# One core, graph layer and gated attention: narrow products in two stretches, a PSUM bank shared, query products of two heads in 32-row tiles

### Which function is being tuned?

```python
h = jnp.einsum('bnf,fu->bnu', x, W_msg)
msg_sum = jnp.einsum('bij,biu->bju', a, h)
...
sx = jnp.einsum('bsh,ndh->bnsd', x, hl_w) + hl_b[None, :, None, :]
q = jnp.einsum('bnsd,neod->bneso', sx, wq)
k = jnp.einsum('bnsd,nod->bnso', sx, wk)
v = jnp.einsum('bnsd,nod->bnso', sx, wv)
scores = jnp.einsum('bnesd,bntd->bnest', q, k) * d ** 0.5 + causal
att = jax.nn.softmax(scores, axis=-1)
qkv = jnp.einsum('bnest,bntd->bnesd', att, v)
...
gs = jax.nn.softmax(jnp.einsum('bnsf,nef->bnse', out, gate_w) + gate_b[None, :, None, :], axis=-1)
mixed = jnp.einsum('bnsed,bnse->bnsd', out.reshape(b, nh, s, ne, d), gs)
```

### What does the change do?

The table of slots is written anew. In `values` the first of the four row chunks moves from slot 6 to slot 11, beside the second; the use "L" moves from slots 7 to slot 0, behind the third and fourth chunk (slot 16 is slot 0 of the next step), and "LT" to slots 2 to 4. The bank O becomes the third bank of SH, and takes small products between the reading of a head's outputs and the next head's first chunk. The query products of heads 0 and 1 are done together in k = 2, those of heads 2 and 3 in k = 3, each pair in two row tiles of 32 and in two banks, with weights that are no longer padded with zeros; qhi, qlo and the DRAM scratch get a place for each head.

```diff
 TAIL_LAG = 3
-LOOK = 2
 X2_RING, MIX_RING = 8, 4
...
-AV_SLOT = [6, 11, 16, 16]
+AV_SLOT = [11, 11, 16, 16]
...
 USES = [
-    ("mT", 0, 0, 1), ("q", 0, 1, 0), ("nat0", 0, 1, 1), ("nat1", 0, 3, 1), ("xnT", 0, 7, 0), ("L", 0, 7, 1),
-    ("LT", 0, 9, 0), ("hu0", 0, 10, 1), ("hu1", 0, 15, 0),
-    ("mT", 1, 0, 1), ("q", 1, 2, 0), ("msg0", 1, 2, 1), ("msg1", 1, 2, 0), ("nat0", 1, 5, 1), ("nat1", 1, 6, 1),
-    ("L", 1, 7, 0), ("fxT", 1, 9, 1), ("LT", 1, 9, 0), ("fxT_b", 1, 9, 0), ("h1T", 1, 14, 1), ("h1T_b", 1, 15, 0),
-    ("xn2T", 2, 0, 0), ("h2", 2, 1, 1), ("sxT", 2, 3, 0), ("h2_b", 2, 3, 1), ("mT", 2, 4, 1), ("q", 2, 6, 0),
-    ("L", 2, 7, 1), ("nat0", 2, 8, 0), ("LT", 2, 8, 1), ("kT", 2, 10, 0), ("nat1", 2, 11, 1),
-    ("mT", 3, 1, 0), ("nat0", 3, 3, 1), ("q", 3, 4, 0), ("foT", 3, 7, 1), ("L", 3, 7, 0), ("foT_b", 3, 8, 1), ("v", 3, 9, 0), ("nat1", 3, 9, 1), ("sxn", 3, 11, 1), ("fg", 3, 13, 0),
-    ("LT", 3, 14, 0), ("fg_b", 3, 15, 1),
+    ("L", 0, 0, 0), ("mT", 0, 0, 1), ("nat0", 0, 2, 2), ("LT", 0, 3, 0), ("nat1", 0, 5, 1), ("xnT", 0, 7, 2),
+    ("hu0", 0, 10, 0), ("hu1", 0, 13, 1),
+    ("L", 1, 0, 0), ("mT", 1, 1, 1), ("msg0", 1, 2, 2), ("LT", 1, 3, 0), ("msg1", 1, 4, 1), ("nat0", 1, 5, 2), ("nat1", 1, 7, 0),
+    ("fxT", 1, 9, 1), ("fxT_b", 1, 9, 0), ("h1T", 1, 14, 1), ("h1T_b", 1, 15, 0),
+    ("L", 2, 0, 0), ("xn2T", 2, 0, 1), ("h2", 2, 1, 2), ("mT", 2, 2, 0), ("sxT", 2, 3, 1), ("h2_b", 2, 3, 1), ("LT", 2, 4, 2),
+    ("qa", 2, 6, 0), ("qb", 2, 6, 1), ("nat0", 2, 8, 2), ("kT", 2, 10, 0), ("nat1", 2, 11, 1),
+    ("L", 3, 0, 0), ("mT", 3, 1, 1), ("LT", 3, 2, 0), ("nat0", 3, 3, 2), ("qa", 3, 5, 0), ("qb", 3, 5, 1), ("nat1", 3, 7, 2),
+    ("foT", 3, 8, 0), ("foT_b", 3, 8, 1), ("v", 3, 9, 1), ("sxn", 3, 11, 0), ("fg", 3, 13, 1), ("fg_b", 3, 15, 0),
 ]
+OB = 2
...
 VECTOR_AT = {
-    "stats": (0, 0), "xn": (0, 3), "upd0": (0, 12), "upd1": (0, 15), "agg0": (1, 2), "agg1": (1, 4), "x2": (1, 5),
-    "stats2": (1, 5), "xn2": (1, 11), "nz": (3, 10), "gate": (2, 12), "gate2": (3, 1), "y": (0, 6), "xc": (0, 6),
+    "stats": (0, 0), "xn": (0, 3), "upd0": (0, 12), "upd1": (0, 14), "agg0": (1, 2), "agg1": (1, 5), "x2": (1, 6),
+    "stats2": (1, 6), "xn2": (1, 11), "nz": (3, 10), "gate": (2, 12), "gate2": (3, 1), "y": (0, 6), "xc": (0, 6),
     "var": (0, 10), "xs": (1, 1), "nzf": (1, 14), "y2": (2, 2), "mean2": (2, 3), "xc2": (2, 3), "var2": (2, 4),
...
         base += q.count * mine
+def uses_through(ph, v, bank, k):
+    return iteration_start(ph, v, bank) + sum(BANK[u] == bank and u[1] <= k for u in ph.uses)
...
     return (v, k + lead) if k + lead < NH else (v + 1, k + lead - NH)
+def pair_head(name, k):
+    return 2 * (k - 2) + (name == "qb")
...
-        qhi = sb("qhi", [P, S], F16)
-        qlo = sb("qlo", [P, S], F16)
+        wq_s = wp_s[:, WP["wq"]]
+        qhi = sb("qhi", [P, 2, S], F16)
+        qlo = sb("qlo", [P, 2, S], F16)
         QT = sb("QT", [P, NH, NE, S], F16)
...
         ST = ctx.enter_context(nc.psum_tensor("ST", [P, 2, 512], F32))
-        O = ctx.enter_context(nc.psum_tensor("O", [P, 512], F32))
-        SH = ctx.enter_context(nc.psum_tensor("SH", [P, 2, 512], F32))
-        q_dram = nc.dram_tensor("q_scratch", (2, 2, D, NE, S), F16, kind="Internal").ap()
+        SH = ctx.enter_context(nc.psum_tensor("SH", [P, 3, 512], F32))
+        O = SH[:, OB]
+        q_dram = nc.dram_tensor("q_scratch", (NH, 2, D, NE, S), F16, kind="Internal").ap()
         nz_dram = nc.dram_tensor("nonzero_scratch", (P, S), BF16, kind="Internal").ap()
...
         placed = sem("weights_placed")
-        q_out = sem("q_in_scratch")
+        q_out = [sem(f"q_in_scratch{i}") for i in range(2)]
         nz_out = sem("nonzero_in_scratch")
...
                                      ).then_inc(m_in[n], 16)
-                    if ph.query(k):
-                        b, n = ahead(v, k, LOOK)
-                        bank, c = use_count(ph, v, "q", k)
-                        ready(sh_free[bank], c + 1)
-                        ready(q_in[(n + 2) % NH], (b + 1 if n >= 2 else b) * 32)
-                        for r, part in enumerate((qhi, qlo)):
-                            sp.dma_start(q_dram[n % 2, r].rearrange("d e s -> e d s"), part[:]).then_inc(q_out, 16)
+                    if k >= 2 and ph.prep:
+                        store_query(ph, v, k, "qa")
+                        store_query(ph, v, k, "qb")
                     if k == 1 and ph.prep:
...
+            def store_query(ph, v, k, name):
+                n = pair_head(name, k)
+                bank, c = use_count(ph, v, name, k)
+                ready(sh_free[bank], c + 1)
+                ready(q_in[n], (v + 1) * 32)
+                for r, part in enumerate((qhi, qlo)):
+                    sp.dma_start(q_dram[n, r].rearrange("d e s -> e d s"), part[:, n % 2]).then_inc(q_out[n % 2], 16)
             def load_query(b, n):
-                ready(q_out, (b * 4 + n + 1) * 32)
+                ready(q_out[n % 2], (b * 2 + n // 2 + 1) * 32)
                 ready(st_full, (b - 1) * 44 + (n + 1) * 11)
...
                     sp.dma_start(QT[2 * D * half:2 * D * half + 2 * D, n].rearrange("p e s -> p (e s)"),
-                                 q_dram[n % 2].rearrange("r d e s -> (r d) (e s)")).then_inc(q_in[n], 16)
+                                 q_dram[n].rearrange("r d e s -> (r d) (e s)")).then_inc(q_in[n], 16)
...
                     wait(pe, sh_free[bank], c)
+                    if bank == OB and ph.block(k, 3):
+                        b, n = head(v, k, 3)
+                        pe.wait_ge(om_done, b * 4 + n + 1)
+                    elif bank == OB and ph.ending:
+                        pe.wait_ge(om_done, B * NH)
                     return SH[:, bank], sh_full[bank]
...
-                def values(b, n, t):
+                def values(b, n, t, k):
...
                         wait(pe, om_done, b * 4 + n)
+                        wait(pe, sh_free[OB], uses_through(ph, v, OB, k))
                     w = S - P * t
...
                         nc.tensor.transpose(dst[0:J, 0:P], top, ident[:]).then_inc(full, 1)
-                    elif name == "q":
-                        n = (k + LOOK) % NH
-                        if k == 2:
-                            done("sxT", 2)
-                        dst, full = shared(name, k)
-                        nc.tensor.matmul(dst, wq_s[:, n, :], sxT[:], start=True, stop=True).then_inc(full, 1)
+                    elif name == "qa":
+                        done("sxT", 2)
+                        both = [shared(q, k) for q in ("qa", "qb")]
+                        for q, (dst, full) in zip(("qa", "qb"), both):
+                            n = pair_head(q, k)
+                            r = slice(D * n, D * n + D)
+                            nc.tensor.matmul(dst, wq_s[r], sxT[r], start=True, stop=True).then_inc(full, 1)
                     elif name in ("nat0", "nat1"):
...
                         nc.scalar.activation(mhi[:], src[0:J, 0:P], ACT.Identity, scale=1.0 / MSCALE).then_inc(mhi_done, 1)
-                    elif name == "q":
-                        b, n = ahead(v, k, LOOK)
+                    elif name in ("qa", "qb"):
+                        n = pair_head(name, k)
                         src, _ = full(name, k)
-                        wait(act, q_out, (b * 4 + n) * 32)
-                        nc.scalar.copy(qhi[:], src).then_inc(qhi_done, 1)
+                        wait(act, q_out[n % 2], ((v + 1) * 2 + n // 2) * 32)
+                        nc.scalar.copy(qhi[:, n % 2], src).then_inc(qhi_done, 1)
                     elif name == "L":
...
                                             src.unsqueeze(1).to_broadcast([P, NH, D]), b4, ALU.mult)
-                nc.vector.tensor_tensor(wq_s[:], wp_s[:, WP["wq"]].unsqueeze(1).to_broadcast([P, NH, NE * D]),
-                                        blocks[:].unsqueeze(2).to_broadcast([P, NH, NE * D]), ALU.mult)
                 nc.vector.tensor_copy(fgT_s[:, 0:NH], wp_s[:, WP["fgate"]])
...
                                                        op0=ALU.mult, op1=ALU.subtract).then_inc(free, 1)
-                    elif name == "q":
-                        b, n = ahead(v, k, LOOK)
+                    elif name in ("qa", "qb"):
+                        n = pair_head(name, k)
                         src, free = full(name, k)
-                        dve.wait_ge(qhi_done, b * 4 + n + 1)
-                        nc.vector.tensor_tensor(qlo[:], src, qhi[:], ALU.subtract).then_inc(free, 1)
+                        dve.wait_ge(qhi_done, (v + 1) * 4 + n + 1)
+                        nc.vector.tensor_tensor(qlo[:, n % 2], src, qhi[:, n % 2], ALU.subtract).then_inc(free, 1)
                     elif name == "kT":
```

More of the change, by code:

```diff
@@ L123, in has @@
     def has(self, name, k):
-        if name in ("xnT", "hu0", "hu1", "msg0", "msg1", "xn2T", "sxT", "kT", "v"):
+        if name in ("xnT", "hu0", "hu1", "msg0", "msg1", "xn2T", "sxT", "qa", "qb", "kT", "v"):
             return self.prep
```

(15 more changed lines are left out.)

### Where does the old version spend its time?

One profiled execution on the slowest core, in us unless ns is written; L12 is line 12 of the kernel. 1 busy time (PEld: TensorE's weight loads), 2 busy tenths in 40 slices (PEclk: granted clock), 3 DMA queues, 4 the chain that ended last, 5 costly groups with the idle time before them and its releaser, 6 DMA issues.

```text
span 1253.1 us, 30462 instructions
## 1 busy us (share of the span) xinstructions
PE 1115.6 (89%) x9492; PEld 644.7 (51%) x9584; DVE 970.0 (77%) x2173; ACT 636.3 (51%) x1330; POOL 594.5 (47%) x475
## 2 busy tenths in 40 slices
PE   4789899999999999999999999999999999998823
PEld 2446464555656455555655455565545555554412
DVE  3577767787878888887888878787888888777476
ACT  1245554645555555545555564555556555554411
POOL 2012352636464564547455463646456454747321
PEclk8789999999999999999999999999999999999956
DMA  3342333333413333241423323241333322130000
GB/s 108 96 125 73 107 81 95 83 104 80 119 49 97 93 82 95 79 115 46 131 66 87 102 67 107 77 120 50 96 93 83 95 80 74 53 101 7 19 17 17
DMA packets 81894, 102.37 MB, mean 82 GB/s; under 512 B 11700, under 2 KB 61364, under 8 KB 81844
## 3 DMA queue, kind: packets, MB, share of 16 engines
q1 hardware_dynamic: 81844, 101.72, 29.1%
HBM read 63.41 MB, written 23.07 MB: 69 GB/s over the span
## 4 chain that ended last, share of the span: by engine, by line
PE 63%; DVE 20%; issue 8%; ACT 2%; DVEq 1%; POOL 1%; POOLq 0%; ACTq 0%
PE O L708 10%; PE MX L678 9%; PE ST L693 8%; PE SH L744 6%; PE SH L715 4%; PE SH L789 4%; PE MX L682 3%; PE SH L761 3%; PE SH L756 3%; PE SH L736 3%; DVE mx L1027 2%; PE ST L696 2%; DVE xn L1045 2%; PE SH L778 2%; DVE zr L1145 2%
## 5 line engine op out<-in xcount | busy, mean ns | idle before, releaser
L1027 DVE TENSOR_REDUCE mx<-MX 128x1 f32<-128x384 f32 (+3 forms) x704 | 430.9, 637 | 113.5 <-PE MX L682 99.1
L886 ACT ACTIVATE PT<-ST 128x512 f32<-128x512 f32 (+1 forms) x704 | 361.3, 558 | 135.5 <-PE ST L696 131.9
L558 POOL TENSOR_TENSOR psum<-PT 128x768 f32<-128x768 f32 x128 | 229.8, 1816 | 178.6 <-ACT PT L886 172.3
L678 PE MATMUL MX<-KT,QT 96*128 96x512 f16 (+3 forms) x1024 | 255.8, 303 | 19.8 <-DVE mx L1027 15.9
L693 PE MATMUL ST<-QT,KT 98*128 98x512 f16 (+1 forms) x704 | 236.4, 364 | 4.3 <-ACT PT L886 2.0
L708 PE MATMUL O<-PT,V 128*32 128x512 f32 (+3 forms) x2048 | 181.8, 444 | 16.4 <-ACT PT L886 16.0
L678 PEld LDWEIGHTS MX<-KT,QT 96*128 96x128 f16 x1024 | 91.6, 98 | 158.8 <-issue 65.1
L682 PE MATMUL MX<-maskneg,identb 128*128 128x128 bf16 (+2 forms) x676 | 162.1, 240 | 0.0
L618 POOL TENSOR_TENSOR trs<-tve,mhalf 128x16 f32<-128x16 f32 x30 | 87.3, 2912 | 146.2 <-DVE tve L1183 144.9
L696 PE MATMUL ST<-masknegT,identb 128*128 128x128 bf16 (+1 forms) x640 | 147.8, 231 | 0.0
L618 POOL TENSOR_TENSOR rs<-ve,mhalf 128x4 f32<-128x4 f32 x32 | 32.6, 1018 | 195.3 <-DVE ve L1040 195.3
(11 more groups left out here) (179 smaller groups left out, 1701.0 us busy)
## 6 DMA issues: line engine op xcount, KB each, us to landing
QT<-q_scratch SPq DMA_DIRECT2D x128, 256.0 KB, 3.8
adj_i<-adj SPq DMA_DIRECT2D x16, 1024.0 KB, 6.4
q_scratch<-qhi SPq DMA_DIRECT2D x64, 128.0 KB
q_scratch<-qlo SPq DMA_DIRECT2D x64, 128.0 KB
mrep<-nonzero_scratch SPq DMA_DIRECT2D x64, 128.0 KB
xin<-x SPq DMA_DIRECT2D x16, 256.0 KB, 3.0
x2ring<-x SPq DMA_DIRECT2D x16, 256.0 KB, 2.5
KT<-khi SPq DMA_DIRECT2D x128, 32.0 KB, 3.1
```

The source lines that it names most:

```text
L558: pool.tensor_tensor(psum[:, e0:e0 + ne], first, second, ALU.add).then_inc(added, 1)
L678: nc.tensor.matmul(MX[:, mx_bank(n, pos), i * w:i * w + w], QT[0:96, n, e0 + i, P * c:P * c + P], KT[0:96, n, 0:w], start=(i == 0), stop=F ...
L886: nc.scalar.activation(PT[:, n % 2, a:a + ne * w], ST[:, (11 * n + c) % 2, 0:ne * w], ACT.Exp, scale=SCALE).then_inc(exp_done, 1)
L1027: nc.vector.tensor_reduce(mx[:, n % 2, e0:e0 + ne, c], tile, AX.X, ALU.max).then_inc(mx_free, 1)
```

### What were the times without the change?

| | before |
|---|---|
| median of 3 runs | 1256.2 us (1253.69 to 1256.59) |
| profiled execution | 1255.02 us |
| its span | 1253.1 us |
| granted TensorE clock, mean | 0.962 |
| TensorE (PE) busy | 1115.6 us (89%) |
| TensorE weight loads (PEld) | 644.7 us (51%) |
| VectorE (DVE) busy | 970.0 us (77%) |
| ScalarE (ACT) busy | 636.3 us (51%) |
| GpSimd (POOL) busy | 594.5 us (47%) |
| chain that ended last | PE 63%, DVE 20%, issue 8%, ACT 2% |

### Faster or slower?

The kernel now needs 7.0% more time.

The changed kernel takes 1341.8 us (1341.45 to 1344.94, 4 runs) against 1255.0 us before (1252.79 to 1256.59, 4 runs): 1.070 times the time, interval 1.068 to 1.072. It is 87 us slower, where about 40 us less was forecast. The profiled execution took 1344.94 us.

The account below looks back on a forecast made before the run. TensorE, busy 89% of the span, was taken to bound the kernel. Savings of 31 and 29 us, less 7 us for new stretches, made 53 us; with a quarter lost, 1216 us was predicted, range 1197 to 1243.

Parts of the forecast that it names:

- less a quarter: Of the 53 us off TensorE, a quarter lost: VectorE nears its limit, and ScalarE and VectorE wait for L in slot 0.
- pairs of query products: Two heads' query products in different row tiles run side by side and cost one: 32 times 0.96 us, 31 us saved.
- two stretches of narrow products fewer for each head: Two of four narrow stretches go in each of 64 heads, about 0.23 us each at their ends: 29 us saved.
- the prediction's way to the other side: L in slot 0 delays mT and maxima 1.65 us, or GpSimd's sum late: 75 us back, 1278 us; slower 0.08.
- The other half of it: GpSimd's partial sum comes too late for L in slot 0; an alternative within the 75 us back, 1278 us.
- the prediction's 31 less 7: Paired query products save 31 us on TensorE, less 7 us for 32 new stretches at an estimated 0.23 us.

### Why was the prediction wrong?

The sum of TensorE's work was about right, and the step behind it was wrong: that work taken off TensorE comes off the time, less a quarter. The prediction reckoned that pairs of query products, and two stretches of narrow products fewer for each head, take 53 us off TensorE, 3.3 us in an iteration of one graph. Added up from the traces (length of an iteration less TensorE's idle time and less what the low clock costs), its work fell by 3.66 us, from 67.99 to 64.33. But an iteration grew from 71.56 to 78.57 us: idle time rose by 6.64 and the clock took 4.03.

1. **The main cause is where L now stands.** L, the sums of a head's exponentials, went from slot 7 to slot 0, straight behind the last AV products (those of the exponentials with the values). L put back at slot 7 made the changed kernel 48 us faster (1294.0 us), and L alone moved to slot 0 in the kernel before made that 48 us slower (1303.0 us), though TensorE's work fell by about 1 us in an iteration. That is the largest part of the 87 us. With L behind AV, TensorE takes 3.39 us from the first maxima of k = 2 to the second, where it took 1.89, and VectorE, which works in order, waits for the second: 1.31 us in k = 1 and 1.20 in k = 2, and not at all with L put back. It can't make this up, and through the three banks of the maxima TensorE waits for it later: 1.99 us ahead of the first maxima of k = 2, 0.62 in the kernel before, none with L put back. This was the prediction's way to the other side, L holding up the maxima and mT, their transposition (1278 us). It was named, and its price of 75 us was of the right size (L moved alone cost 48 us net of some 16 us of work saved), but it was given too little chance, 0.08. L held up mT where it was moved alone, by 1.70 us in k = 1, since ScalarE converts mT there behind its copy of L. The other half of it, that GpSimd's partial sum comes too late for L, didn't happen: TensorE waited for it once, for 0.4 us. That both runs give 48 us is in part chance. Put back, L gave its time back in k = 0 and k = 1; moved alone, it cost it in k = 1 and k = 2, where 2.0 us of an iteration are a wait for a bank that L had covered.

2. **VectorE had no room.** The prediction saw VectorE busy 77% of the span and allowed a quarter of the saving for its limit. The share hides the steps: of 71.56 us of an iteration VectorE was idle 12.37, and 4.98 of these lay in k = 3; in k = 0, 1 and 2 it was idle 1.69, 2.46 and 3.25. TensorE itself was idle 3.57 us, so the two ran nearly in step, and a new wait of either was soon a wait of both. In the changed kernel VectorE's idle time is 17.68 us.

3. **TensorE's waits cost more than they last.** The granted clock fell from 2.4 to 1.2 GHz in all 11 iterations where it stood 1.80 us in k = 2 (0.34 us more soon after in 7 of them), in 8 where it stood 3.06 us in k = 0, and in 4 where it stood 1.99 us at the start of k = 2. It stayed low for 3.4 us, and in 3 iterations for 6.8 us in k = 2, some 6 of them unbroken work: the keys' product kT took 2.08 us there, 1.07 in the kernel before, and the doubled AV stretch 3.21, which at the full clock of k = 0 takes 1.71. On average this is 4.03 us in an iteration, more than the savings. In the kernel before, the same iterations show no time at the low level. The same wait doesn't always do it: that of 3.06 us left the clock at 1.00 in 3 of the 11 iterations, that of 1.99 us in 7.

4. **Two further moves of the table cost time too, and they don't add up singly.** VectorE's 1.52 us for mT in k = 2 are of mT's own move from slot 4 to slot 2; with L put back alone they were 1.97. mT put back took off 29 us (1312.8 us). The first AV chunk alone moved to slot 11 in the kernel before cost 13 us (1268.3 us), where 15 us were reckoned as saved: TensorE's work fell by 0.13 us for each head instead of 0.23, and it waited 1.59 us more in an iteration, 1.14 of it for a bank. The moves need each other: TensorE's 3.06 us in k = 0 go, to none or 0.27, with either L or the first AV chunk put back, and its 1.80 us in k = 2 go, to 0.19 or none, with either L or mT put back. What each bears of the 39 us that L alone doesn't explain stays open.

5. **The query pair saves what was said, and blocks what wasn't thought of.** Two heads' products take 1.06 us where one took 0.96, so about 0.86 us go for each pair, 27 us in all; the prediction's 31 less 7 was near. In the changed kernel a wait of TensorE for such a conversion is small, 0.4 us in an iteration. But the pair needs two shared banks at one moment and holds both until ScalarE and VectorE have converted two heads. With AV and L back at their old slots and the pair kept, L waited up to 4.1 us for such a bank to be converted by VectorE, and the kernel took 1345.9 us. With L and mT put back and the banks rearranged, k = 2 was the one step that stayed much too long (20.83 us against 17.96), with the pair waiting 2.3 us for a bank, and the kernel took 1280.9. The Trainium skill says in "TensorEngine Tiling (Array Packing)", section "PSUM Bottleneck", that tiling speeds up TensorE but not the evacuation of PSUM, whose copies may become the limit. The trace with the 4.1 us agrees: that wait is for VectorE's conversion. Whether an order of the banks exists in which the pair pays, or the conversions of two heads in one step are too much for VectorE in any, is open; none of those run had k = 2 free of such queueing.

6. **A suspicion that fell.** In k = 0 VectorE's mean and centring in the tail of an earlier graph now meet GpSimd's partial sum and take 1.75 and 2.24 us, 0.17 and 0.69 before. With both moved four slots ahead they took 0.17 and 0.69, VectorE's busy time fell by 31.7 us, and the kernel became only 6.5 us faster (1335.3 us): VectorE then waited 1.8 us for ScalarE's square, and TensorE 1.8 us for VectorE ahead of the sixth maxima instead of the ninth.

### What carries over to other kernels?

When two engines go in step through a few banks, as here, a product must be judged by what it delays for the other engine, not only by what it costs its own: here work made shorter and put into one block starved the reader, and the wait came back on the side that was to gain. Look at the idle time of the second engine step by step, not at its share of the span. And a product that fills two shared banks at once, as the pair did, needs both free ahead of it, and what follows it needs another.

### What was not expected of the hardware?

The low clock: waits of TensorE of 1.80 to 3.06 us were followed by 3.4 us at 1.2 GHz, in 3 of 11 iterations by 6.8 us, though TensorE then worked without a break. And the same wait did it in one iteration and not in the next: 3.06 us in 8 of 11, 1.99 us in 4.

The contention of VectorE with GpSimd. The timelines of GpSimd, VectorE and TensorE of the changed kernel in k = 0:

```profile
642.71 3.59 POOL L566 TENSOR_TENSOR psum<-PT 128x768 f32<-128x768 f32 x2 [3.59 <-ACT PT L901]
642.82 1.75 DVE L1187 TENSOR_SCALAR tmean<-tsum 128x16 f32<-128x16 f32 x1
644.60 2.24 DVE L1190 TENSOR_TENSOR txc<-ty,tmean 128x512 f32<-128x512 f32 x1
647.72 0.61 PE L691 MATMUL MX<-KT,QT 96*128 96x512 f16 x1 [3.06 <-DVE mx L1040]
```

An operation on 16 columns that otherwise takes 0.17 us takes 1.75 beside one of GpSimd's additions (1.82 us each), and ends about when it ends. The Trainium skill, "SBUF — State Buffer", section "SBUF: two separate sides", says that VectorE in a 2-port mode, or with two inputs in SBUF, and GpSimd lock the port pair they share for a whole instruction, and the other engine blocks. The trace agrees, with 1.75 us against 0.17. Not every operation beside an addition is slowed: a sum over 16 columns (fsum) took 0.17 us beside one in the same trace.
